# Layer 0's softmax weights on VectorE: one reciprocal and scale per graph in place of one per half of the heads

### What does this kernel compute?

```python
qkv = (x @ W_qkv).reshape(B, N, HEADS, 3, DIM_HEAD)
dots = jnp.einsum('bhid,bhjd->bhij', q, k) * scale
dots = jnp.where(m2, dots, -big)
attn = jax.nn.softmax(dots, axis=-1) * LA
attn = attn + LG * adj + LD * jnp.exp(-dist)
out = jnp.einsum('bhij,bhjd->bhid', attn, v)
out = jnp.transpose(out, (0, 2, 1, 3)).reshape(B, N, HEADS * DIM_HEAD)
return out @ W_out + b_out
```

### Which lines change?

The row sums and weights of the two halves become one tile each, with the half as an axis. One `weights` waits for the exponentials of both halves, inverts and scales all eight heads, and the two calls of `weigh` then form the probabilities. For graph 0 the measuring of x of pair 2 moves from between the two halves to behind both.

```diff
-        self.negmax, self.rowsum, self.weight = ([sb(f"{x}{s}", [N, HEAD_PAIRS]) for s in range(2)] for x in ("negmax", "rowsum", "weight"))
+        self.negmax = [sb(f"negmax{s}", [N, HEAD_PAIRS]) for s in range(2)]
+        self.rowsum, self.weight = (sb(x, [N, 2, HEAD_PAIRS]) for x in ("rowsum", "weight"))
...
-                                        bias=self.negmax[s][:, c:c + 1], accum_out=self.rowsum[s][:, c:c + 1])
+                                        bias=self.negmax[s][:, c:c + 1], accum_out=self.rowsum[:, s, c:c + 1])
...
-    def weigh(self, dve, chain, g, s):
+    def weights(self, dve, chain, g):
+
+        nc = self.nc
+        dve.wait_ge(self.exp_done, 2 * g + 2)
+        chain.link(nc.vector.reciprocal(self.weight[:], self.rowsum[:]))
+        chain.link(nc.vector.tensor_scalar(self.weight[:], self.weight[:], self.row_lambda[:, g:g + 1], None, ALU.mult))
+        if g % 2 == 0:
+            dve.wait_ge(self.gate_done, g // 2 + 1)
+
+    def weigh(self, g, s):
 
         nc, m, gg = self.nc, g // 2, g % 2
-        dve.wait_ge(self.exp_done, 2 * g + s + 1)
-        chain.link(nc.vector.reciprocal(self.weight[s][:], self.rowsum[s][:]))
-        chain.link(nc.vector.tensor_scalar(self.weight[s][:], self.weight[s][:], self.row_lambda[:, g:g + 1], None, ALU.mult))
-        if gg == 0 and s == 0:
-            dve.wait_ge(self.gate_done, m + 1)
         for c in range(HEAD_PAIRS):
-            last = nc.vector.scalar_tensor_tensor(out=self.prob[s][:, c, :], in0=self.ps_score[s][:, c * N:(c + 1) * N], scalar=self.weight[s][:, c:c + 1],
+            last = nc.vector.scalar_tensor_tensor(out=self.prob[s][:, c, :], in0=self.ps_score[s][:, c * N:(c + 1) * N], scalar=self.weight[:, s, c:c + 1],
                                                   in1=self.gate[m % 2][:, gg, :], op0=ALU.mult, op1=ALU.add)
...
-        self.weigh(dve, chain, 0, 0)
+        self.weights(dve, chain, 0)
+        self.weigh(0, 0)
+        self.weigh(0, 1)
         self.magnitude_x(dve, 2)
-        self.weigh(dve, chain, 0, 1)
...
-            self.weigh(dve, chain, g + 1, 0)
-            self.weigh(dve, chain, g + 1, 1)
+            self.weights(dve, chain, g + 1)
+            self.weigh(g + 1, 0)
+            self.weigh(g + 1, 1)
```

### Where does the old version spend its time?

One profiled execution on the slowest core, in us unless ns is written; L12 is line 12 of the kernel. 1 busy time (PEld: TensorE's weight loads), 2 busy tenths in 40 slices (PEclk: granted clock), 3 DMA queues, 4 the chain that ended last, 5 costly groups with the idle time before them and its releaser, 6 DMA issues.

```text
span 292.0 us, 6335 instructions; the slowest of 8 cores (288.5 to 292.0 us)
## 1 busy us (share of the span) xinstructions
PE 261.9 (90%) x1924; PEld 192.0 (66%) x1924; DVE 236.5 (81%) x738; ACT 209.9 (72%) x617; POOL 146.5 (50%) x279
## 2 busy tenths in 40 slices
PE   6697999999999999999987999998999999667860
PEld 6584778777787777877765665545666667445640
DVE  2968789697897988888888389996898997989883
ACT  2586877777687677776876347778778886687864
POOL 1160242633527435173385754448366656176874
PEclk9999999999999999999999899999999999999996
DMA  6899997000000000000011413332131121312413
GB/s 178 203 336 207 203 182 298 1 2 1 3 0 2 2 1 2 1 2 0 10 30 36 74 37 72 72 74 51 37 61 36 37 47 37 65 38 47 133 66 117
DMA packets 31170, 20.47 MB, mean 70 GB/s; under 512 B 26144, under 2 KB 27296, under 8 KB 30752
## 3 DMA queue, kind: packets, MB, share of 16 engines
q1 hardware_dynamic: 31136, 20.06, 29.0%
HBM read 11.67 MB, written 2.10 MB: 47 GB/s over the span
## 4 chain that ended last, share of the span: by engine, by line
issue 35%; POOLq 21%; POOL 18%; PE 14%; DMA 5%; DVE 3%; SPq 2%; ACT 2%; ACTq 0%; DVEq 0%
PE bank L88 9%; DMA a_w_out<-in_w_out 5%; POOLq L844 4%; POOL s_x L353 4%; POOLq L350 4%; POOL a_xb L318 3%; POOL a_w_raw L1368 3%; POOL n_y L1400 2%; PE bank L1275 2%; POOLq L352 2%; PE bank L1281 2%; POOLq L332 2%; POOLq L348 2%; POOL n_shift L846 2%; POOLq L336 2%
## 5 line engine op out<-in xcount | busy, mean ns | idle before, releaser
L421 ACT ACTIVATE bank<-bank,a_negmax 128x128 f32<-128x128 f32 x128 | 44.1, 352 | 17.1 <-DVE a_negmax L544 17.0
L556 DVE SCALAR_TENSOR_TENSOR a_prob<-bank,a_weight,a_gate 128x128 f32<-128x128 f32 x128 | 36.0, 344 | 1.1
L331 POOL TENSOR_TENSOR a_gate<-a_exp_adj,s_adj 128x256 f32<-128x256 f32 x8 | 6.6, 825 | 57.3 <-ACT a_exp_adj L414 57.3
L88 PE MATMUL bank<-a_xt_hi,a_w_hi 128*128 128x256 f16 x128 | 35.1, 274 | 0.0
L88 PE MATMUL bank<-a_xt_lo,a_w_hi 128*128 128x256 f16 x128 | 34.9, 273 | 0.0
L88 PE MATMUL bank<-a_xt_hi,a_w_lo 128*128 128x256 f16 x128 | 34.9, 273 | 0.0
L742 PE MATMUL bank<-a_w_out,a_ctx_t 128*128 128x256 f32 x128 | 32.2, 397 | 0.0
L421 ACT ACTIVATION_READ_ACCUMULATOR bank<-bank,a_negmax 128x1 f32 x128 | 27.8, 217 | 0.0
L742 PEld LDWEIGHTS bank<-a_w_out,a_ctx_t 128*128 128x128 f32 x128 | 24.6, 202 | 3.6
L852 ACT ACTIVATE s_x<-n_y,n_shift,n_rstd 128x256 f32<-128x256 f32 x41 | 24.1, 591 | 3.7 <-POOL n_shift L846 3.6
L544 DVE TENSOR_REDUCE a_negmax<-bank 128x4 f32<-128x512 f32 x32 | 20.6, 684 | 6.1 <-PE bank L704 5.7
(11 more groups left out here) (199 smaller groups left out, 782.1 us busy)
## 6 DMA issues: line engine op xcount, KB each, us to landing
a_xt<-in_xt SPq DMA_DIRECT2D x8, 256.0 KB, 15.5
s_x<-in_x SPq DMA_DIRECT2D x2, 1024.0 KB, 15.3
result<-s_x SPq DMA_DIRECT2D x7, 256.0 KB, 2.1
a_w_raw<-in_w_qkv SPq DMA_DIRECT2D x3, 512.0 KB, 6.1
s_adj_t<-in_adj_t SPq DMA_DIRECT2D x1, 1024.0 KB, 19.9
s_adj<-in_adj SPq DMA_DIRECT2D x1, 896.0 KB, 16.9
a_w_out<-in_w_out SPq DMA_DIRECT2D x1, 512.0 KB, 13.9
b_w_in<-in_w SPq DMA_DIRECT2D x1, 512.0 KB, 15.6
```

The source lines that it names most:

```text
L88: last = nc.tensor.matmul(dst, left[a][kt], right[b][kt], start=i == 0, stop=i == len(passes) - 1)
L421: last = nc.scalar.activation(block, block, ACT.Exp, bias=self.negmax[s][:, c:c + 1], accum_out=self.rowsum[s][:, c:c + 1])
L556: last = nc.vector.scalar_tensor_tensor(out=self.prob[s][:, c, :], in0=self.ps_score[s][:, c * N:(c + 1) * N], scalar=self.weight[s][:, c: ...
```

### How long did it take before?

| what | value |
|---|---|
| time, median of 3 runs | 295.47 us (294.24 to 296.68) |
| span of the profiled execution, slowest core (core 3) | 292.0 us |
| spans of all cores | 288.5 to 292.0 us |
| PE busy | 261.9 us (90%) |
| DVE busy | 236.5 us (81%) |
| ACT busy | 209.9 us (72%) |
| POOL busy | 146.5 us (50%) |
| four probability operations (L556), x128 | 36.0 us, 344 ns each |
| exponentials (L421), x128 | 44.1 us, 352 ns each, and 27.8 us for their accumulator reads |
| weight loads of the transposes (L715), idle before | 8.0 us, 5.4 us of it until DVE's a_prob |

### What happened to the run time?

The kernel now needs 5.1% more time.

The changed kernel takes 311.27 us (median of 4 runs, 308.11 to 322.55) against 295.31 us for the kernel before (4 runs): the ratio is 1.051, with a 95% interval of 1.046 to 1.057. The direction was forecast; 301.0 us with 305.5 us as upper bound was not enough. The ratio of each experiment is to runs of the kernel before that were taken beside it (median 296.37 us). The profiled execution has a span of 310.8 us on its slowest core, again core 3, with all cores between 303.5 and 310.8 us.

What follows compares the result with a forecast made beforehand. The prediction took TensorE to set the pace in layer 0, with late probabilities exposed in some graphs: 3.6 + 3.2 - 1.3 = 5.5 us, and 295.5 + 5.5 = 301. It forecast 301.0 us, between 297.0 and 305.5.

Steps and rivals of the forecast that it cites:

- TensorE set the pace before the change: Middle of layer 0: TensorE is busy for all 35.00 us of the stretch, at the full clock.
- what the wait costs in a slot: Four exponentials take 1.38 us: first half's probabilities end 1.4 us later, second half's and VectorE's following work about 1.0 us.
- the loss would stay to the end: Behind layer 0 TensorE is full too, so the 5.5 us loss stays: 295.5 + 5.5 = 301.
- 4 at 0.8: Layer 0: 4 graphs whose 0.6 us of slack leaves 0.8 us exposed each, 3.2 us; other slots hide all.
- can come on top: Slot shown: maxima start with no idle time before them, so VectorE's 1.0 us of the previous slot can add.
- 3 graphs at 1.2: Near the start and in the last two graphs TensorE already waits for probabilities; each loses about 1.2 us, 3.6 us.
- 1.3 us taken off because a delayed TensorE gives the other engines slack back: Deduction of 1.3 us from the summed graph losses, where a delayed TensorE gives the others slack back.
- The way to the other side: Transposes meet slack nearly everywhere; 6.4 us of freed VectorE time shortens four VectorE-late slots by 0.4 us, for 294 us.

### Why was the prediction right in direction and wrong in size?

**The main cause: the first half's weights now wait for the second half's exponentials.** A kernel that kept all 32 narrow pairs and changed only this wait (with the measuring of x at graph 0 placed as in the change) took 314.08 us, against 311.27 for the change and 295.31 before. The prediction had this cause and its cost in a slot right; it missed how the delay travels on through VectorE and what it does to the first and last graphs. Merging saves VectorE 6.4 us of work (236.5 to 230.1 us busy) and buys it with 23 us more of waiting for the exponentials (11.7 to 34.7 us).

**Right: that TensorE set the pace before the change, what the wait costs in a slot, and that the loss would stay to the end.** TensorE was busy for all of the 35 us read in the middle. Four exponentials at 0.346 us apart were forecast to delay the first half's probabilities by 1.4 us; the slot read in both traces shows 1.44. The second half and all that follows on VectorE was put at 1.0 us late, and the same slot shows 0.97. From the first transposes of graph 15 to the end it was 132.3 us before and is 131.6 (core 2), so all but 0.7 us of the loss stayed.

**Wrong: four graphs in the middle that lose 0.8 us each ("4 at 0.8"), 3.2 us.** The trace shows 7.2 us more over the twelve slots from graph 1 to graph 13 (a slot is one graph's round of the loop). The step counted only slots where late probabilities meet TensorE in the same slot. For that alone it was not short: in the kernel before, the first half's probabilities ended 0.6 to 1.0 us ahead of their transposes in four of these slots and 1.2 to 1.6 us in the others (slowest core), and a delay of 1.44 us exposes 2.5 us in all, an estimate from these slots. The step named VectorE's 1.0 us of the slot before ("can come on top") and gave it no term. That was the larger part: with a VectorE reduction of 1.075 us, whose result nobody uses, added behind the second half in the kernel before, and the probabilities of a slot as early after its maxima as before, these twelve slots alone took 6.3 us more. That kernel took 304.74 us. In the changed kernel with the residual moved ahead of the weights, into the wait, VectorE's tail is back in time and the probabilities stay late: it took 304.51 us, and only 2.0 of the 7.2 us remained. The same move in the kernel before took 294.47 us, 0.4% less, so it is repair and hardly a gain of its own. The two add to 8.3 and not to 7.2, so they overlap somewhat; the added reduction is also 0.1 us longer than the delay that it stands for.

The mechanism that the runs point to is a loop: maxima, exponentials, weights, probabilities, residual, preparation, next maxima. Where VectorE starts its maxima with no idle time before them, 1.0 us more in the chain makes the next maxima later, and so the next probabilities. The transposes' slack hides that at first; once it is used up, VectorE's chain sets the length of the slot. With the added reduction the slots kept their 9.1 us up to graph 6 and grew from graph 7 on. The changed trace has three slots of 9.1 us (TensorE's pace, as before) and nine of 9.4 to 11.0 us, in which TensorE waits for VectorE. In seven of the nine the maxima began with at most 0.04 us of idle time before them. In the other two, graphs 6 and 8, they did not (0.35 and 0.62 us): there the scale of the weights took 0.66 and 1.31 us in place of 0.23 (core 2) behind a GpSimd operation. The kernel before has such hold-ups too, and together they are no shorter (1.8 us over the usual length of a scale on the slowest core, against 1.7), but there the slack hid them.

**Wrong: three graphs near the start and the end that lose 1.2 us each ("3 graphs at 1.2"), 3.6 us.** They cost 8.0 us on core 2: 2.8 from the first maxima to graph 0's transposes, 1.8 from there to graph 1's, 3.4 in the last two slots. With graphs 0, 14 and 15 put back alone the kernel took 303.76 us, 2.5% of the 5.1% returned, and the last two slots took 16.65 us where the change took 20.40. The step had no term for the clock, which in the changed kernel fell behind the long waits at both ends (last section). And at graph 0 it missed two things in the code. ScalarE makes a copy of q_t between the two halves' exponentials, and the measuring of x, for which TensorE waits ahead of the first transposes, went behind both halves. In the changed kernel's timeline (core 3):

```profile
25.42 0.70 ACT L407 ACTIVATE a_q_t<-bank,a_back 128x512 f32<-128x512 f32 x1
...
27.63 0.20 DVE L552 RECIPROCAL a_weight<-a_rowsum 128x8 f32<-128x8 f32 x1 [1.84 <-ACT bank L422]
...
28.14 2.16 DVE L561 SCALAR_TENSOR_TENSOR a_prob<-bank,a_weight,a_gate 128x128 f32<-128x128 f32 x8
...
30.21 0.68 DVE L494 TENSOR_REDUCE a_x_most<-a_xt 128x1 f32<-128x512 f32 x1
30.94 0.18 PEld L140 LDWEIGHTS bank<-s_ident,a_x_most 128*128 128x128 f32 x1 [3.79 <-DVE a_x_most L494]
```

TensorE's loads stand for 3.79 us until the measure of x is done, where it was 1.1 us before. How the 2.8 us divide between the copy, the wait and the moved measuring was not tried.

**Wrong: 1.3 us taken off because a delayed TensorE gives the other engines slack back.** Nothing of it showed between the ends and the middle: the twelve middle slots took 116.60 us with the ends slow and 116.58 with the ends repaired. Whether neighbouring slots in the middle give slack to each other was not tried.

**The way to the other side,** that freed VectorE time shortens VectorE's slots, is there in kind: with the wait held equal, merging takes 0.29 us off a middle slot on average (116.60 against 120.08 us for twelve). The wait costs more than that gives: it delays the first half by 1.4 us.

The Trainium skill's page "Perfetto Trace Analysis", section "Optimizing Scalar/DVE Operations", advises larger operations if the engine is saturated, and says: "If Scalar/Vector aren't saturated, but are causing bubbles on other engines, breaking up instructions may allow work to be completed sooner." The trace agrees with the second: VectorE was 81% busy, and joining two instructions made the waits of TensorE's weight loads for the probabilities 14.5 us out of 5.4.

### What carries over to other kernels?

Merging two small operations merges their waits. Price the merge by the later of the two inputs (1.4 us here) against the instruction saved (0.4 us), and then follow both edges: the result that another engine waits for, and the time at which the merging engine itself is done. Where an engine starts its next round with no idle time before it, a microsecond added to its serial chain carries over into the next round, and once the slack of its consumer is used up (here from graph 7 on) it is on the path. Work that is ready can be moved into the wait (here 311.27 to 304.51 us). Look also at the first and last rounds, where the order of the work differs.

### What did the runs show of the hardware?

A scale of 128x8 elements, 232 ns as a median, took 1.27 us once. GpSimd had started an addition 0.03 us earlier:

```profile
105.35 1.26 POOL L319 TENSOR_TENSOR a_xb<-s_x,a_b_out 128x512 f32<-128x512 f32 x1 [0.20 <-issue]
105.38 1.27 DVE L553 TENSOR_SCALAR a_weight<-a_weight,a_row_lambda 128x8 f32<-128x8 f32 x1
```

It happens in the kernel before as well (scales of up to 1047 ns), never to the reciprocal (203 to 204 ns in the changed kernel, 164 to 179 before). The Trainium skill's page "SBUF — State Buffer", section "SBUF: two separate sides", says that the port pair that VectorE shares with GpSimd is an exclusive lock: a VectorE operation in a mode that uses two ports, or a GpSimd operation, takes it for the whole instruction, and the other blocks. If the scale ran in such a mode, which no run here shows, it has to wait out the addition. The trace agrees with that: the two end within 0.04 us of each other here, and the two other long scales of this core, 629 and 453 ns, also end 0.03 us behind a GpSimd operation.

The granted clock fell where TensorE stood longest. In the changed kernel its loads waited 3.44 us for the probabilities of graph 14, up to 167.31 us. The windows around it (clock third from the end), and that from graph 0's transposes on, which follow a wait of 3.79 us:

```profile
160.00:165.00 5.00, 4.11 (x42) 3.23 (x40) 2.91 (x6) 3.26 (x17) 4.17 (x8) 1.00 0.45 59
165.00:170.00 5.00, 2.69 (x9) 1.52 (x10) 4.46 (x15) 1.95 (x6) 2.88 (x3) 0.64 0.00 0
170.00:172.00 2.00, 2.00 (x9) 1.20 (x9) 1.15 (x2) 0.81 (x2) 1.68 (x2) 0.50 0.48 95
...
31.00:36.00 5.00, 5.00 (x31) 4.17 (x32) 2.08 (x6) 1.68 (x3) 0.00 (x0) 0.50 0.88 267
```

Between 170 and 172 us and between 31 and 36 us the clock is at its lower level, 1.2 GHz. The transposes of graph 14's halves, from 167.31 and 170.78 us on, took 1.12 and 1.06 us for four; in the kernel before, at the full clock, the same took 0.65 and 0.60 us. So a wait that lets the clock fall costs more than its own length. How much in one slot can be read in the kernel with graphs 0, 14 and 15 put back: from graph 14's transposes to graph 15's, core 4 had a mean clock of 0.82 and core 2 the full one, in the same execution:

```profile
158.05:167.46 9.41, 9.40 (x62) 6.21 (x63) 7.23 (x22) 5.62 (x21) 6.07 (x7) 0.82 0.15 28
159.24:167.45 8.21, 7.84 (x62) 5.42 (x62) 6.99 (x21) 5.30 (x21) 6.06 (x7) 1.00 0.17 32
```

The slot is 1.2 us longer where the clock is lower. In the changed kernel the clock fell on all eight cores in the first and the last of these slots (means of 0.70 to 0.84 from graph 0 to 1 and 0.75 to 0.86 from graph 14 to 15, where the kernel before has 1.00), and not in the twelve between. That goes with last slots that differ from core to core: 11.8 us on core 3 (clock 0.75) and 10.4 on core 5 (0.86) in the same execution. How much of the 8.0 us at the ends is the clock's was not separated.
